# Attention in fp32 on one NeuronCore: scores in three PSUM banks with one exponential per head, maxima in four banks, new orders in the other stages

## The chip, the cores and the metric

The kernel runs on one core of a Trainium2 chip. The metric is the time of one execution in device microseconds (us). Five engines run beside one another, each with its own list of instructions, and meet at semaphores: PE (TensorE, matrix products), ACT (ScalarE, functions), DVE (VectorE, element-wise work and reductions), POOL (GpSimd) and SP (SyncE), which here issues all the DMA transfers. PE writes its results to PSUM, which has 8 banks; one bank holds 512 fp32 columns for each of the 128 partitions. PE loads a block of weights first (the profile shows that as PEld) and then streams columns past it.

## The reference

```python
qkv = x @ Wqkv.T                      # x: 4 batches x 1024 tokens x 256
pf = scan(step, (mW1, mb1, mW2, mb2)) # 8 chunks: gradient, momentum, decay
mem_tok = mem_read(Q, pf)             # silu(Q @ W1.T + b1) @ W2.T + b2
tokens = concatenate([P, mem_tok, x]) # 16 + 1024 + 1024 tokens
q, k, v = split(tokens @ Wqkv_attn.T) # 16 heads of 16
attn = softmax(causal(q @ k.T / 4))   # over all tokens
y = gelu((attn @ v) @ Wo.T @ ffW1.T + ffb1) @ ffW2.T + ffb2
out = y[:, 16 + 1024:]
x1 = layernorm(x + out * mem_read(q_of(out), pf))
h = silu(lin(x1, w1)) * lin(x1, w2)   # 256 -> 1024
h = gelu(lin(h, h1)); h = gelu(lin(h, h2))
return layernorm(x1 + lin(h, w3))     # 1024 -> 256
```

Only the last 1024 tokens of each batch are queries; keys and values come from all three parts. The weights of `lin` are ternary values times a scale for each output.

## The kernel before, in words

Everything is fp32. Where a matrix product must be close to fp32, each operand is cut into a high and a low part of a shorter type, and three products are added up (hi by hi, hi by lo, lo by hi). ACT writes the high part and DVE subtracts it to get the low one, so most results pass PSUM, ACT, DVE.

**Scan, 0 to 214 us.** Eight dependent steps train the small memory network. Beside it, the weights of the gated network are loaded in slices, cut in two parts and stored; DVE looks whether any low part is not zero.

**Projections, 214 to 374 us.** Eight tiles of 512 tokens. For each, PE computes eleven groups in the order of `PROJ` (line 101): queries q0 and q1, keys of the tokens kx0 and kx1, the memory's hidden layer z, values vx0 and vx1, keys and values of the memory's tokens km0, km1, vm0, vm1 (products at L1093). They go to five banks in turn (0, 1, 2, 3, 7) by a `BankPlan` of 15 slots a tile, four of them empty (L103 to L109), so q0 of a tile waits until vm1 of the tile before has been read (by DVE, L1843). SP stores the results in DRAM. From tile 3 on, PE also computes row maxima of the first attention unit between groups (`EARLY`, L258), in banks 4 to 6, with DVE reducing them.

Behind the last tile stand, in PE's order: a 1-column product for the flag "some low part is not zero" (L1136; DVE L1854 to L1858), the turn of the first maxima (L1158, `turn_max`), twelve more maxima, and the first four pairs of scores.

**Attention, to 1625 us.** Sixteen units: one batch and four heads each. A unit has two halves of 512 queries. For each half it goes over blocks of 128 keys, 13 and 17 of them, 30 steps a unit (`unit`, L1204). Scores stand with the keys on the partitions. The softmax needs each query's maximum ahead of the exponential, so the maxima are computed apart: products with the queries on the partitions (120 chunks a unit, L1078), which DVE reduces (L1783, or L1780 with the causal mask). `turn_max` turns the finished maxima (at steps 8 and 23), ACT copies them (L1501), SP stores them as extra rows of the query stack (four small DMAs, `store_neg`), and the score product then subtracts them by itself.

At step b, PE issues the scores of block b + 2 (`AHEAD` = 2), in two pairs of heads (L1173), each pair into a pair of banks (0 and 1, or 2 and 3); maxima at three places (`PLACES`), after each pair and between the two parts of the values, in banks 4, 5, 6; and the values of block b (L1198, sums in bank 7), in two parts of 256 query columns. ACT takes a pair of heads in one exponential over two banks (L1511, 128x1024). `slot_free` (L1139) holds PE before a pair until the pair two before it has been taken. POOL clears what lies above the diagonal (L917) in the last blocks of a half. ACT copies the finished sums out (L1518).

**Mix, 1625 to about 1905 us.** Eight tiles of 512 tokens go through `Wo` and `ffW1` (one matrix, eight hidden parts f), the output o in two halves, the memory read z, its result r times o plus x, and a layer norm in two products, mean and var (with a matrix of 1/256). The order is written out by `mix_order` (L115); result n goes to bank n % 8 and waits for the reader of result n - 8. PE's products are at L1260 and, for o, L1283. DVE cuts (L1884), subtracts the mean (L1933), and prepares a later tile's sums (`invert_sums`, L1870); POOL then multiplies by them (L937).

**Gated network, about 1911 us to the end.** Two copies of the code stand there, with and without low parts of the weights; a branch on the flag (L1387 to L1390 on PE) chooses. The inputs of all three passes have the two-part form. First comes tile 0's first layer alone (u and w, `first_layer`, L1331), then tiles of g, h, d and the next tile's first layer (L1313). Weights of the first layer are in SBUF from early on (`ffw_first`); those of the others (`ffw_rest`, 8.7 MB) are loaded by SP in three transfers (L809 to L810) after the last tile of mix has let go of the space and x1 has been cut.

```python
    out = hidden(0, *range(KF))
    for i in range(NT):
        out += [("o", i, 0)] + ([("var", i - 1, 0)] if i else []) + [("o", i, 1)]
        out += hidden(i + 1, 0, 1) + [("z", i, 0)] + hidden(i + 1, 2, 3, 4)
        out += [("r", i, m) for m in range(KD)] + hidden(i + 1, 5, 6, 7) + [("mean", i, 0)]
```

Of the kernel before, what the change touches and what calls it, by code (L numbers as in the profile page):

```python
# [17 lines left out]
FF = 1024  # L18
# [40 lines left out]
class BankPlan:  # L59
# [6 lines left out]
    def __init__(self, owners, slots, banks=8, names=None):  # L66

        self.owners, self.banks, self.names = owners, banks, names or range(banks)
        assert slots % banks == 0 and len(owners) == slots
        self.per = {e: sum(o == e for o in owners) for e in ("act", "dve")}  # L70
        self.used = sum(o is not None for o in owners)

    def bank(self, slot):
        return self.names[slot % self.banks]
# [29 lines left out]
PROJ_BANKS = (0, 1, 2, 3, 7)  # L104
EARLY_FROM, EARLY_SLOTS = 3, range(1, 9)
PROJ_SLOTS = len(PROJ)
PROJ += [None] * (-len(PROJ) % len(PROJ_BANKS))
PROJ_PLAN = BankPlan([n and ("act" if n.startswith("vx") else "dve") for n in PROJ], len(PROJ), len(PROJ_BANKS), PROJ_BANKS)
PROJ_HI = [n for n in PROJ if n and not n.startswith("v")]  # L109
# [25 lines left out]
MIX_CUT = [sum(x[0] in "foz" for x in MIX[:n + 1]) for n in range(len(MIX))]  # L135

# [70 lines left out]
MAX_BANKS = 3  # L207
# [14 lines left out]
PLACES = 3  # L222


def score_slots():

    slots = []
    for b in range(BLOCKS_UNIT):
        for ti in range(HALVES):
            if TURN_STEP[ti] == b:  # L230
                slots.append(("turn", 1 - ti, ti, None))
        slots += [("scores", (b + AHEAD) // BLOCKS_UNIT, (b + AHEAD) % BLOCKS_UNIT, pair) for pair in range(GROUP // PAIR)]
    return slots


SLOTS = score_slots()
assert len(SLOTS) % 2 == 0
SLOT_OF = {x[0:1] + x[2:]: i for i, x in enumerate(SLOTS)}
# [28 lines left out]
def build(nc, xT, WqkvT, Wq, param0, PT, WaT, mix_w0, ffw0, cols0, x_tile, out_tile):  # L267
# [16 lines left out]
    with ctx:  # L284
# [99 lines left out]
        mix_w = [sb(f"mix_w_{p}", [P, MIX_W], F32R) for p in ("hi", "lo")]  # L384
        mem_w = [sb(f"mem_w_{p}", [P, D], F32R) for p in ("hi", "lo")]
# [27 lines left out]
        sb("mix_pad", [P, 3072])  # L413
# [15 lines left out]
        x1_p, a_p = (parts(n, k) for n, k in (("x1", KD), ("a", KF)))  # L429
# [3 lines left out]
        ffw_rest = sb("ffw_rest", [P, SLICES, AT_W1], F32R)  # L433
# [6 lines left out]
        ffw_lo_p = [sb(f"ffw_lo_p{n}", [P, KF, P], F32R) for n in range(2)]  # L440
# [51 lines left out]
        f1_ps = [ps[:, 4 + n % MAX_BANKS, :] for n in range(KD * FF // TILE)]  # L492
# [4 lines left out]
        sc_ps = [ps[:, 2 * n:2 * n + 2, :] for n in range(2)]  # L497
        mx_ps = [ps[:, 4 + n, :] for n in range(MAX_BANKS)]
        chunk_ps = {c: mx_ps[e % MAX_BANKS] for e, c in enumerate(MAX_CYCLE)}
        nt_ps = [sc_ps[SLOT_OF[("turn", ti, None)] % 2][:, 0, :] for ti in range(HALVES)]  # L500
        po_ps = ps[:, 7, :]

        def score_ps(b, pair):
            return sc_ps[SLOT_OF[("scores", b, pair)] % 2]
# [36 lines left out]
        any_ready, any_sum, general_ready = sem("any_ready"), sem("any_sum"), sem("general_ready")  # L541
# [19 lines left out]

        F1_AFTER = EARLY_FROM - 1
# [8 lines left out]
        def _(sp):  # L571
# [59 lines left out]
            def store_tile(b, half, last, first_unit=False):  # L631
# [10 lines left out]
                if i == 0:  # L642
# [3 lines left out]
                    sp.dma_start(f1_in[:, :, :].rearrange("p k n -> p (k n)"), mix_w0[:, KD * D:KD * D + KD * FF]).then_inc(f1_loaded, 16)  # L646
                if i == F1_AFTER + 1:
                    sp.wait_ge(f1_copied, KD * FF // TILE)
                    sp.dma_start(f1_dram, f1_st[:, :, :].rearrange("p k n -> p (k n)")).then_inc(f1_stored, 16)
# [10 lines left out]
                sp.wait_ge(proj_dve, PROJ_PLAN.read_out(i, PROJ.index("q1"))[1])  # L660
                for part in range(2):
                    sp.dma_start(rows(q_dram[part], at), q_st[part][:, :, :].bitcast(F32)).then_inc(proj_stored["q"], 16)
                sp.wait_ge(proj_dve, PROJ_PLAN.read_out(i, PROJ.index("kx1"))[1])
# [3 lines left out]
                sp.wait_ge(proj_act, PROJ_PLAN.read_out(i, PROJ.index("vx1"))[1])  # L667
                sp.dma_start(*heads_of(vx_st, b, 1 + T // P + at // P)).then_inc(proj_stored["vx"], 16)

                sp.wait_ge(proj_dve, PROJ_PLAN.read_out(i, PROJ.index("km1"))[1])  # L670
                for part in range(2):
                    sp.dma_start(rows(k_dram[part], P + at), km_st[part][:, :, :].bitcast(F32)).then_inc(proj_stored["km"], 16)
                sp.wait_ge(proj_dve, PROJ_PLAN.read_out(i, PROJ.index("vm1"))[1])
# [25 lines left out]

            for half in range(HALVES):  # L700
                store_tile(0, half, False)
# [6 lines left out]
            def store_neg(u, ti, par):  # L708

                sp.wait_ge(negT_copied, HALVES * u + ti + 2)  # L710
                for hl in range(GROUP):
                    first = HEAD_ROWS * (hl % 2) + CONST
                    sp.dma_start(q_stack[par][first:first + COMB + 1:COMB, hl // 2, ti * TILE:(ti + 1) * TILE].bitcast(F32),
                                 neg_row[2 * hl:2 * hl + 2, :].bitcast(F32)).then_inc(neg_stored[ti], 16)

            store_neg(0, 0, 0)
            for n in N_PROJ:
                sp.wait_ge(proj_stored[n], 16 + 16 * N_PROJ[n] * NT)
            sp.wait_ge(slice_stored, 16 + 32 * SLICES)
            load_v(0)  # L720
# [73 lines left out]
            for i in range(NT):  # L794
                if i + 2 < NT:
                    next_o(i + 2)
                if i:
                    store_x1(i - 1)
# [3 lines left out]
            sp.wait_ge(x1_stored, 16 * NT)  # L802


            sp.wait_ge(o_lo, NT)
            sp.dma_start(o_in, tile(x1_tiles, 0)).then_inc(x1_loaded, 16)
# [152 lines left out]
        def _(pe):  # L959
# [275 lines left out]
            for e in range(EARLY_END, MAX_START):  # L1235
                max_entry(0, 0, e)
# [822 lines left out]
```

## Time and profile before

| what | us |
|---|---|
| median of 3 timed runs (2595.97, 2599.88, 2600.16) | 2599.88 |
| the profiled execution | 2595.38 |
| its span in the profile | 2593.6 |
| PE busy | 2458.1 (95%) |
| PE loading weights | 1476.5 (57%) |
| DVE busy | 1661.2 (64%) |
| ACT busy | 1482.5 (57%) |
| POOL busy | 242.2 (9%) |

An engine's busy time is the union of its instructions' bars. PE takes up the next matmul before the last one has left it, so its bars overlap, and a bar can hold a wait: a busy share near 100% does not mean that PE could do no more. The granted clock of PE is given in the profile as a share of full speed. The profiled execution is one of the faster ones, 4.5 us under the median of the three.

### The profile page before, as it was taken

Reading aid. Unit: us, or ns where it says so; the run is one execution under the profiler, and the core shown is the slowest. Engines: PE = TensorE matmul, PEld = TensorE weight load, DVE = VectorE, ACT = ScalarE, POOL = GpSimd, SP = SyncE. Lnnn points to the kernel's source line nnn. Section 1 sums busy time; section 2 is a strip of 40 time slices with the busy share of each in tenths; the row PEclk is TensorE's granted clock in tenths of the full one; section 3 lists DMA queues with packets and bytes.
Section 4 is the critical chain, followed back from the end, with each engine's and each line's share of the span. In section 5 each row is a group of like instructions: output and inputs, shape, how many; then the busy total and the mean of one; then the engine's idle time right before and its main releaser. Section 6 shows DMA issues by size and latency. Waiting matters only on the chain. (4 is left out here: it accounts for less than half of the span.)

```text
span 2593.6 us, 41900 instructions
## 1 busy us (share of the span) xinstructions
PE 2458.1 (95%) x15862; PEld 1476.5 (57%) x15862; DVE 1661.2 (64%) x3236; ACT 1482.5 (57%) x1921; POOL 242.2 (9%) x332
## 2 busy tenths in 40 slices
PE   7898989999999999999999999988979999999998
PEld 4556654444444444444444443666658888888886
DVE  3555677888888888888888884677533343423432
ACT  3433337667767667667667678666644444434442
POOL 5120000110110110110110102111100000000000
PEclk9999989999999999999999999999989999999999
DMA  4557851111011111011111011211040000000000
GB/s 168 202 224 251 298 217 47 57 54 55 26 37 57 57 53 57 14 49 57 57 53 57 10 53 42 92 59 65 33 187 3 22 24 24 8 16 24 24 16 8
DMA packets 80349, 185.58 MB, mean 72 GB/s; under 512 B 11506, under 2 KB 31474, under 8 KB 73458
## 3 DMA queue, kind: packets, MB, share of 16 engines
q1 hardware_dynamic: 80180, 183.32, 20.0%
q8 instruction: 107, 1.75, 0.3%
q14 instruction: 62, 0.51, 0.1%
HBM read 106.72 MB, written 76.04 MB: 70 GB/s over the span
## 5 line engine op out<-in xcount | busy, mean ns | idle before, releaser
L1511 ACT ACTIVATE probs<-ps 128x1024 f32<-128x1024 f32 (+3 forms) x960 | 848.6, 938 | 335.7 <-PE ps L1173 335.4
L1783 DVE TENSOR_REDUCE cmax<-ps 128x1 f32<-128x512 f32 (+4 forms) x1408 | 734.9, 570 | 152.1 <-PE ps L1078 145.5
L1078 PE MATMUL ps<-k_stack,q_stack 64*128 64x512 f32 (+4 forms) x1920 | 553.3, 423 | 21.2 <-DVE cmax L1780 8.5
L1198 PE MATMUL ps<-probs,v_aug 128*32 128x256 f32 (+2 forms) x6656 | 542.6, 400 | 0.1
L1078 PEld LDWEIGHTS ps<-k_stack,q_stack 64*128 64x128 f32 x1920 | 266.3, 184 | 326.2 <-DVE cmax L1783 151.7
L1173 PE MATMUL ps<-q_stack,k_stack 64*128 64x512 f32 (+2 forms) x1920 | 355.4, 426 | 14.5 <-ACT neg_row L1501 8.1
L1780 DVE CUSTOM_DVE_ANT_0 masked<-ps,mask_qk 128x512 bf16<-128x512 f32 x512 | 331.9, 686 | 43.3 <-PE ps L1078 42.2
L1173 PEld LDWEIGHTS ps<-q_stack,k_stack 64*128 64x128 f32 x1920 | 168.7, 185 | 187.9 <-ACT probs L1511 83.2
L1313 PE MATMUL ps<-a_hi,ffw_rest 128*128 128x512 f32 x640 | 251.9, 394 | 0.3 <-PEq L1340 0.3
L1663 ACT ACTIVATE full<-ps,cols 128x512 f32<-128x512 f32 x128 | 88.4, 691 | 281.2 <-PE ps L1313 281.2
L1313 PE MATMUL ps<-a_lo,ffw_rest 128*128 128x512 f32 x640 | 249.1, 389 | 0.0
L1198 PEld LDWEIGHTS ps<-probs,v_aug 128*32 128x32 f32 x6656 | 132.7, 108 | 204.3 <-issue 186.7
L917 POOL TENSOR_SCALAR_AFFINE_SELECT probs<-probs 128x256 f32<-128x256 f32 x256 | 103.4, 410 | 1107.4 <-ACT probs L1511 1105.0
L1313 PE MATMUL ps<-b_hi,ffw_rest 128*128 128x512 f32 x512 | 199.2, 389 | 0.0
L1313 PE MATMUL ps<-b_lo,ffw_rest 128*128 128x512 f32 x512 | 199.2, 389 | 0.0
L1971 DVE TENSOR_TENSOR a_lo<-full,a_hi 128x512 fp32r<-128x512 f32 x64 | 44.3, 692 | 177.5 <-ACT a_hi L1664 177.5
L1971 DVE TENSOR_TENSOR b_lo<-full,b_hi 128x512 fp32r<-128x512 f32 x64 | 44.3, 692 | 157.0 <-ACT b_hi L1664 157.0
L1313 PEld LDWEIGHTS ps<-a_hi,ffw_rest 128*128 128x128 f32 x640 | 120.2, 188 | 27.1 <-issue 2.1
L1313 PEld LDWEIGHTS ps<-a_lo,ffw_rest 128*128 128x128 f32 x640 | 120.2, 188 | 26.4 <-issue 1.7
L1313 PE MATMUL ps<-x_hi,ffw_first 128*128 128x512 f32 x256 | 103.7, 405 | 7.5 <-issue 7.1
L1313 PEld LDWEIGHTS ps<-b_hi,ffw_rest 128*128 128x128 f32 x512 | 96.1, 188 | 19.9
L1313 PEld LDWEIGHTS ps<-b_lo,ffw_rest 128*128 128x128 f32 x512 | 96.1, 188 | 19.9
(219 smaller groups left out, 2690.7 us busy)
## 6 DMA issues: line engine op xcount, KB each, us to landing
k_stack<-k_hi SPq DMA_DIRECT2D x32, 544.0 KB
ffw_in<-ffw SPq DMA_DIRECT2D x8, 1408.0 KB, 8.8
ffw_hi<-ffw_hi_st SPq DMA_DIRECT2D x8, 1408.0 KB, 4.8
ffw_lo<-ffw_lo_st SPq DMA_DIRECT2D x8, 1408.0 KB, 5.7
k_stack<-k_lo SPq DMA_DIRECT2D x16, 544.0 KB
v_in<-v_rows SPq DMA_DIRECT2D x16, 544.0 KB, 7.0
q_stack<-q_hi SPq DMA_DIRECT2D x32, 256.0 KB
ffw_rest<-ffw_hi SPq DMA_DIRECT2D x2, 4096.0 KB, 19.0
```

The source lines that it names most:

```text
L917: nc.gpsimd.affine_select(out=p_t, in_=p_t, compare_op=ALU.is_ge, fill=0.0, base=0, pattern=[[0, PAIR], [1, P]], channel_multiplier=-1).th ...
L1078: nc.tensor.matmul(chunk_ps[(ti, m)][:, 0:w], q_stack[par][rows, hl // 2, q0:q0 + P], k_stack[par][rows, hl // 2, first:first + w], start= ...
L1173: mm = nc.tensor.matmul(dst[:, at:TILE], k_stack[par][rows, pair, k * P:(k + 1) * P], q_stack[par][rows, pair, q0 + at:q0 + TILE], start=T ...
L1198: mm = nc.tensor.matmul(po_ps[VW * hl:VW * (hl + 1), at:upto], v_aug[par][:, k, VW * hl:VW * (hl + 1)], p_t, start=s == 0, stop=s == len(E ...
L1313: mm = nc.tensor.matmul(ps[:, plan6.bank(slot), :], w, x, start=k == 0, stop=k == len(pairs) - 1)
L1511: nc.scalar.activation(probs[:, n % NP_SLOTS, :, first:TILE], score_ps(b, pair)[:, :, first:TILE], ACT.Exp, scale=SCALE).then_inc(exp_done, 1)
L1663: nc.scalar.activation(full6[:, m % 2, :], p, ACT.Gelu, scale=scale[:, m:m + 1])
L1780: nc.vector.tensor_tensor_reduce(out=masked[:, hl % 2, 0:w], in0=chunk, in1=mask_qk[:, TILE - w:TILE], scale=1.0, scalar=-3e38, op0=ALU.ad ...
L1783: nc.vector.tensor_reduce(dst, chunk, AX.X, ALU.max).then_inc(max_taken, 1)
L1971: nc.vector.tensor_tensor(dst[1][:, m, :], full6[:, m % 2, :], dst[0][:, m, :].bitcast(F32), ALU.subtract).then_inc(ffn_dve, 1)
```

## The change

The banks and orders change; the arithmetic does not.

- **Attention.** Maxima get four banks (4, 5, 6, 3) and two places a step in place of three. The scores of a head get a bank of their own out of three (0, 1, 2) in one ring that runs through all units, with the turns of the maxima in it (`SCORE_RING`). ACT computes one exponential for each head (512 columns) and counts each. PE waits, before a pair of scores, until the heads three places earlier in the ring have been taken (`bank_free`). In a step the first pair of scores and its maxima stand before the values' first part, the second pair and its maxima between the two parts.
- **Projections.** A ring of the five banks runs through all tiles without empty slots (`Ring`, `PROJ_RING`), with the flag's product after tile 2 and the first turn of maxima after tile 6. `store_neg` of the first unit stands ahead of the last tile's stores on SP's queue; the first values are loaded at tile 3.
- **Into attention.** The first four pairs of scores alternate with two maxima each, four maxima follow; ACT loads the table of the exponential ahead of them, and waits for the stores of the projections piece by piece.
- **Mix.** `invert_sums` of a tile moves from hidden parts 1 and 5 to part 0 and to after z. The banks are shifted so that the gated network's first groups find theirs free.
- **Into the gated network.** The cut of x1's first tile moves to after the last o. The branch comes before the last z; r, mean and var of the last tile stand inside the gated network's first layer. The later layers' weights get three tensors of their own: the first is loaded once the last o is done, the other two once the last residual is done, and the store of the last x1 comes behind them.

```diff
-MAX_BANKS = 3
+MAX_BANKS, EARLY_BANKS = 4, 3
...
-PLACES = 3
+PLACES = 2
...
+def score_ring():
+    def scores(u, b):
+        return [("scores", u, b, hl) for hl in range(GROUP)]
+    out = [x for b in range(AHEAD) for x in scores(0, b)]
+    for u in range(UNITS):
+        for b in range(BLOCKS_UNIT):
+            out += [("turn", u + 1 - ti, ti) for ti in range(HALVES) if TURN_STEP[ti] == b and u + 1 - ti < UNITS]
+            after, x = divmod(b + AHEAD, BLOCKS_UNIT)
+            out += scores(u + after, x) if u + after < UNITS else []
+    return out
...
+SCORE_BANKS = 3
...
+class Ring:
+    def __init__(self, steps, reader, banks):
+        self.steps, self.banks = steps, banks
+        self.at = {x: n for n, x in enumerate(steps)}
+        self.readers = [reader(x) for x in steps]
+    def bank(self, *x):
+        return self.banks[self.at[x] % len(self.banks)]
+    def given(self, *x):
+        n = self.at[x]
+        return self.readers[n], self.readers[:n + 1].count(self.readers[n])
+    def before(self, *x):
+        n = self.at[x] - len(self.banks)
+        return self.given(*self.steps[n]) if n >= 0 else None
...
+def mix_bank(n):
+    return (n - (n == len(MIX) - 1) + 3) % 8
...
+            def bank_free(n):
+                n -= SCORE_BANKS
+                if n < 0:
+                    read_out(*PROJ_RING.given(*last_of[n + SCORE_BANKS]))
+                elif SCORE_RING[n][0] == "turn":
+                    _, u, ti = SCORE_RING[n]
+                    pe.wait_ge(negT_copied, HALVES * u + ti + 2)
+                else:
+                    _, u, b, hl = SCORE_RING[n]
+                    pe.wait_ge(exp_done, GROUP * (BLOCKS_UNIT * u + b) + hl + 1)
...
-                    for pair in range(GROUP // PAIR):
+                    def scores_and_maxima(pair):
                         after, x = divmod(b + AHEAD, BLOCKS_UNIT)
                         if not (after and last):
-                            slot_free(u, SLOT_OF[("scores", x, pair)], last)
                             scores(u + after, par ^ after, x, pair)
                         maxima(b, pair)
-                    values(u, par, b, lambda: maxima(b, 2))
+                    scores_and_maxima(0)
+                    values(u, par, b, lambda: scores_and_maxima(1))
...
             for b in range(AHEAD):
                 for pair in range(GROUP // PAIR):
-                    if b:
-                        pe.wait_ge(exp_done, 2 * (b - 1) + pair + 1)
-                    elif score_ps(0, pair) is sc_ps[SLOT_OF[("turn", 0, None)] % 2]:
-                        pe.wait_ge(negT_copied, 2)
                     scores(0, 0, b, pair)
+                    for _ in range(2):
+                        max_entry(0, 0, rest.pop(0))
+            for e in rest:
+                max_entry(0, 0, e)
...
-                    nc.scalar.activation(probs[:, n % NP_SLOTS, :, first:TILE], score_ps(b, pair)[:, :, first:TILE],
-                                         ACT.Exp, scale=SCALE).then_inc(exp_done, 1)
+                    for e in range(PAIR):
+                        nc.scalar.activation(probs[:, n % NP_SLOTS, e, first:TILE], score_ps("scores", u, b, PAIR * pair + e)[:, first:TILE],
+                                             ACT.Exp, scale=SCALE).then_inc(exp_done, 1)
...
+                if i == TURN_AFTER:
+                    ring_free(i, "turn")
+                    turn_into(first_nt_ps, 0)
...
-                    if 0 < i < NT - 1 and m in (1, 5):
-                        invert_sums(i + 1, 2 + m // 4)
+                    if 0 < i < NT - 1 and m == 0:
+                        invert_sums(i + 1, 2)
...
                     mix_low(kind, i, m, [t[:, 0, :] for t in hz_p], z_full)
+                    if i + 2 < NT:
+                        invert_sums(i + 2, 3)
...
+                mix_steps("z")
                 pe.wait_ge(first_loaded, 16)
-                first_layer(-1, 0, MEAN_AT)
-                skip(-1, FFN_MEAN, FFN_MEAN + 1)
-                first_layer(-1, MEAN_AT, KF)
+                pe.wait_ge(x1_lo, 1)
+                for m in range(KF):
+                    if m == MEAN_AT:
+                        skip(-1, FFN_MEAN, FFN_MEAN + 1)
+                    weighted(-1, f"u{m}", x1_p)
+                    if m == 0:
+                        mix_steps("r")
+                    if m == 1:
+                        mix_steps(("mean",))
+                    if m == 3:
+                        mix_steps(("var",))
+                    weighted(-1, f"w{m}", x1_p)
...
+            sp.wait_ge(mix_ready, MIX_AT[("o", NT - 1, KD - 1)] + 1)
+            load_rest(0)
...
+                sp.wait_ge(res_done, KD * NT)
+                load_rest(1)
+                load_rest(2)
```

## Rows read from the trace of the kernel before

**Rows 1.** Windows: start:end, length, busy us per engine (count), clock, DMA share, GB/s
```profile
214.00:374.50 160.50, 144.05 (x674) 104.27 (x672) 100.12 (x187) 59.48 (x96) 0.00 (x0) 0.97 0.73 260
390.70:1564.50 1173.80, 1149.94 (x9957) 507.12 (x9956) 991.03 (x2366) 823.65 (x963) 117.00 (x258) 1.00 0.14 46
1564.50:1625.00 60.50, 56.56 (x561) 23.53 (x559) 25.10 (x47) 50.78 (x61) 14.25 (x20) 1.00 0.16 47
1625.00:1884.60 259.60, 231.00 (x913) 173.08 (x908) 177.16 (x171) 168.92 (x263) 36.71 (x21) 0.97 0.18 62
1884.60:1928.60 44.00, 29.39 (x85) 18.93 (x85) 18.37 (x23) 16.26 (x26) 2.48 (x2) 0.74 0.66 250
1928.60:2593.60 665.00, 652.88 (x2816) 528.32 (x2816) 234.15 (x306) 280.39 (x424) 0.00 (x0) 0.99 0.05 18
```

**Rows 2.** Timeline, one attention step: start, length, engine, line, operation, count, [idle before <- releaser]
```profile
794.80 0.73 PE L1173 MATMUL ps<-q_stack,k_stack 64*128 64x512 f32 x4
...
795.34 1.94 ACT L1511 ACTIVATE probs<-ps 128x1024 f32<-128x1024 f32 x2 [0.75 <-PE ps L1173]
795.37 0.40 PE L1078 MATMUL ps<-k_stack,q_stack 64*128 64x512 f32 x2
...
795.69 0.64 PE L1198 MATMUL ps<-probs,v_aug 128*32 128x256 f32 x8
795.80 2.48 DVE L1783 TENSOR_REDUCE cmax<-ps 128x1 f32<-128x512 f32 x4 [1.05 <-PE ps L1078]
...
796.26 0.78 PE L1078 MATMUL ps<-k_stack,q_stack 64*128 64x512 f32 x2
...
797.54 0.74 PE L1173 MATMUL ps<-q_stack,k_stack 64*128 64x512 f32 x4
...
798.09 1.02 ACT L1511 ACTIVATE probs<-ps 128x1024 f32<-128x1024 f32 x1 [0.81 <-PE ps L1173]
```

**Rows 3.** Groups by shape, ACT, 600 to 1400 us: count | busy us, mean ns | idle before
```profile
L1511 ACT ACTIVATE probs<-ps 128x512 f32<-128x512 f32 x42 | 22.8, 596 | 27.5 <-PE ps L1173 27.5
L1511 ACT ACTIVATE probs<-ps 128x256 f32<-128x256 f32 x40 | 13.2, 382 | 26.5 <-PE ps L1173 26.5
```

**Rows 4.** Waits, 390.7 to 1564.5 us: engine, line <- releaser: total us, times, longest
```profile
PEld ps L1078 <- DVE cmax L1783: 138.9, 314, 1.6
```

**Rows 5.** Timeline, from the last projections to the first values
```profile
374.43 1.28 DVE L1843 TENSOR_TENSOR vm_st<-ps,v_bias 128x512 f32<-128x512 f32 x2
...
383.02 1.64 PE L1173 MATMUL ps<-q_stack,k_stack 64*128 64x512 f32 x4
...
385.71 5.76 ACT L1511 ACTIVATE probs<-ps 128x1024 f32<-128x1024 f32 x6
...
386.79 1.71 PE L1173 MATMUL ps<-q_stack,k_stack 64*128 64x512 f32 x4 [2.12 <-ACT probs L1511]
...
390.68 1.08 PE L1198 MATMUL ps<-probs,v_aug 128*32 128x512 f32 x4
```

**Rows 6.** Waits of the projections, 214 to 374.5 us
```profile
PE ps L1093 <- DVE vm_st L1843: 10.2, 6, 2.7
```

**Rows 7.** Waits of the mix stage, 1625 to 1884.6 us
```profile
PE ps L1260 <- ACT sq L1630: 13.9, 6, 2.3
```

**Rows 8.** Timeline, a tile of the mix stage, DVE
```profile
1699.17 1.75 DVE L1870 RECIPROCAL mix_in<-mix_in 128x256 f32<-128x256 f32 x1
...
1705.99 1.28 DVE L1933 TENSOR_TENSOR dev<-res,ps 128x512 f32<-128x512 f32 x2
```

**Rows 9.** The branch's line: duration ns min/median/max, first and last start us
```profile
L1390 PEldq COMPARE_BRANCH  x1: 6062/6062/6062, 1905.1 to 1905.1; - x1
```

**Rows 10.** Timeline, last z of mix and first product of layer g
```profile
1884.64 2.07 PE L1260 MATMUL ps<-k_stack,memz_hi 128*128 128x512 f32 x4 [2.79 <-DVE k_stack L1884]
...
1928.59 0.47 PE L1313 MATMUL ps<-a_hi,ffw_rest 128*128 128x512 f32 x1 [0.30 <-PEq L1340]
```

**Rows 11.** DMA issues: count, KB each, median us from issue to landing
```profile
ffw_rest<-ffw_hi SPq DMA_DIRECT2D x2, 4096.0 KB, 19.0
```

More of the change, by code:

```diff
@@ L73, in bank @@
     def bank(self, slot):
-        return self.names[slot % self.banks]
+        return slot % self.banks
     def ready(self, i, slot):
@@ L221 @@
 TURN_LAG = 1
-PLACES = 3
[L225 to L238, printed above, removed]
+PLACES = 2
[8 more added lines that the diff above has]
+            out += scores(u + after, x) if u + after < UNITS else []
+    return out
+SCORE_RING = score_ring()
+SCORE_AT = {x: n for n, x in enumerate(SCORE_RING)}
+SCORE_BANKS = 3
 def pair_cut(e):
@@ L427, in build @@
         sb = sb_in(ctx)
-        x1_p, a_p = (parts(n, k) for n, k in (("x1", KD), ("a", KF)))
+        x1_p = parts("x1", KD)
+        ffw_lo_p = [sb(f"ffw_lo_p{n}", [P, KF, P], F32R) for n in range(2)]
+        a_p = parts("a", KF)
         act_u = sb("act_u", [P, 2, TILE])
@@ L1302, in group @@
                 def group(i, slot, pairs, lo_at=None, inputs=None):
+                    if isinstance(i, int) and i < 0 and slot < FFN_U + 8:
+                        x = max(n for n in range(len(MIX)) if mix_bank(n) == plan6.bank(slot))
+                        pe.wait_ge(given[MIX_READER[x]], MIX_GIVEN[x])
                     e, n = plan6.bank_free(i, slot)
@@ L1589, in _, with squares_of, standard @@
             load_table(ACT.Gelu_apprx_tanh)
-            for kind, i, m in MIX:
+            def squares_of(i):
+                act.wait_ge(dev_done, KD * (i + 1))
+                for k in range(KD):
+                    nc.scalar.activation(sq[:, k, :], dev[:, k, :], ACT.Square).then_inc(sq_done, 1)
+            def standard(i):
+                load_table(ACT.Sqrt)
+                p = mix_psum("var", i, 0)
+                if i:
+                    act.wait_ge(rstd_done, i)
+                nc.scalar.activation(std[:, :], p, ACT.Sqrt, bias=eps_col[:, :]).then_inc(mix_act, 1)
+                load_table(ACT.Silu if i == NT - 1 else ACT.Gelu_apprx_tanh)
+            for kind, i, m in MIX[:MIX_END + 1]:
                 if kind == "f":
@@ L1650, in first_layer @@
                         hi(m - 1)
-                    if m == MEAN_AT and squares:
-                        squares()
+                    if m in between:
+                        between[m]()
                 hi(KF - 1)
```

339 lines of the change are left out of this document (170 added, 169 removed).

## The prediction, made before the changed kernel was run

> **What bounds the kernel now.** I read the engine shares by stretch first [rows 1]. The reader is to see that one stage, attention, takes 1173.8 of 2593.6 us from its first values to the start of the last unit: fifteen units of 78.25 us, and that TensorE (PE) is busy there for 1149.94 us with the clock at full, VectorE (DVE) for 991 and ScalarE (ACT) for 824. Then the timeline of one step of the thirty in a unit [rows 2]: four score matmuls at 794.80, two maxima at 795.37, the values' first part at 795.69, two maxima at 796.26, the values' second part, and the next step at 797.54, 2.74 us later. Two maxima that run side by side last 0.40 us (795.37); those at 796.26 last 0.78, so the second started 0.38 late. DVE explains it: its four reductions of this step run on end from 795.80, (2.48 - 0.68) / 3 = 0.60 apart, and with three banks the fourth maximum waits until the first has been taken. The waits say the same over the stage: 138.9 us of weight loads of maxima held up by a reduction [rows 4]. So "98% busy" is not a full PE: matmul bars overlap and cover the wait.
>
> The Trainium skill, "Trainium Kernel Development and Optimization", Performance Expectations, says that matmul busy time is a bad measure of distance from peak, because matmuls are pipelined. The trace agrees: 138.9 us of waits lie inside a stage shown 98% busy. Were the busy row taken at its word, attention could give back 1173.8 - 1149.94 = 24 us at most; that is a rival below.
>
> **The change part by part.**
>
> *Maxima in four banks, two per half step.* A pair finds both banks free if the pair two half steps earlier was taken. DVE takes a pair in 0.43 (start to first reduction, 795.37 to 795.80) + 0.68 + 0.60 = 1.71 us; two half steps will be over 2.2. The wait goes. What is late next is not DVE: 991 / 15 = 66 us a unit.
>
> *New order in a step.* Half a step becomes: two scores, two maxima, one values part. From rows 2: four scores last 0.73 and a side-by-side pair 0.40, so the second pair starts 0.33 after the first, and the maxima 0.57 - 0.33 = 0.24 after that. Maxima to values: 0.32. A values part to what follows: 0.57 (795.69 to 796.26). Sum 0.24 + 0.32 + 0.57 = 1.13 us for PE.
>
> *Scores in three banks, one exponential per head.* Before, ACT could hold one pair of banks while PE filled the other. Now the next pair needs the bank of the previous pair's first head. That makes a loop: scores to exponential 0.54 (794.80 to 795.34), one head of 512 columns 0.596 [rows 3], its end to the next scores 0.06 (385.71 + 1.02 = 386.73 to 386.79 [rows 5], 1.02 as at 798.09 in rows 2). Sum 1.19 us, just above PE's 1.13: so a half step is 1.19 and a step 2.38, and PE, DVE and ACT are all near it. ACT itself has room: pairs of 512-wide exponentials take 22.8 / 21 = 1.09, thus 0.49 apart, 0.98 for two heads against 1.94 - 1.02 = 0.92 for a pair in one, 60 x 0.06 = 4 us more on 824 / 15 = 55 us a unit.
>
> *A unit.* Eighteen ordinary steps: 18 x 2.38 = 42.8. Two steps whose new scores are 256 wide (exponential 0.382 [rows 3], loop below PE's pace) 2.1 each and two of 384 at 2.2: 8.6. Two turns of the maxima, whose bank must pass through ACT before it is free: about 0.7 each on top, 1.4. Eight steps have undivided values; there maxima of one half sit close to the next scores and the loop counts alone: per half 2.1 + 2.38 + 2.38 + 3.2 = 10.1, where 3.2 holds the copy of the finished output, now queued on ACT behind exponentials that come later, with the values behind it on PE. That is 20.2, dearer than now. Total 73.0; 0.5 more for collisions with DVE at 90%: 73.5, so -4.75 a unit, -71 over fifteen. The last unit has no maxima of a next one; it runs at 60.5 [rows 1], and there the 1.19 loop is a loss: 17 steps of its second half at some 2.2 instead of (60.5 / 2) / 17 = 1.78, about 7, and 1 in the first half. Attention: -63. Bounds: -100 (latency 0.43 from score to exponential where maxima precede: unit 71) and +10 (no gain but the last unit's loss).
>
> *Projections in a ring.* q0 of a tile waits now for the reading of vm1, the last thing of the tile before: 10.2 us over six tiles [rows 6]. In the ring it waits for vx1, long read. Next late is the cut of x, on DVE ahead of those reads. -8, with part of the clock's 3% there. Bounds -2 and -13.
>
> *Into attention.* From the last projections (374.43) to the first values (390.68) it takes 16 us now: the flag's sum, the turn, twelve maxima alone, then scores at 383.02, and a table load before the first exponential [rows 5]. Flag, turn, the store of negatives on SP's queue (four DMAs ahead of tile 7's stores) and load of values go to earlier tiles, beside projections that run anyway; scores interleave with maxima. First scores at about 375.4 (after the vm reads), four pairs by 1.19 to 380.2, DVE's twelve maxima to 375.8 + 12 x 0.6 = 383, PE some three ahead: values at about 381.5. -9. Bounds -3 and -11.
>
> *Mix.* Before "var", PE waits for squares in six tiles, 13.9 us [rows 7]. The chain starts at DVE's reciprocal at 1699.17, which precedes the last hidden parts, the cut of o and the deviations at 1705.99 [rows 8]; it moves to after z, four hidden parts and the residual earlier. That removes the gaps; but GpSimd's product then runs beside other DVE subtractions, ahead of the residual: I give back 1 us a tile. Clock 0.97 there [rows 1] is 7.8 us of lost full-speed time, of which half goes with the gaps: -12. Bounds -4 and -20.
>
> *Into the gated network.* 1884.64 to 1928.59 [rows 10] holds 76 matmuls at 652.88 / 2816 = 0.232 (rows 1) and 8 fp32 ones at twice that: 21 us of work in 44, with the clock at 0.74. The first layer now fills the waits of the last mix tile. The branch, 6.06 us [rows 9], was behind the last "var"; now it stands ahead of z, begins at 1884.64 - 2.79 = 1881.85 at the latest, covers z's existing wait and delays it by 3.3 to 1887.9. Then 21 of work, 3 of waits (z's cut, residual, Sqrt tables between Silu) and 2.6 of lower clock (0.26 of 44, 11.4, is lost now; I keep under a quarter of it): 1914.5. -14. The first 4 MB of weights, 19 us from issue to landing [rows 11], leave at 1882: in time. Bounds -4 and -21.
>
> The Trainium skill, "Advanced Engine Details and Errata", Control Flow Timing, prices a compare-and-branch at about 108 ns; the trace's 6.06 us differs, and the measurement decides. By the page's figure the sum would be 3.3 lower.
>
> Sum: 63 + 8 + 9 + 12 + 14 = 106 off 2595.4 us, the profiled run's own time (span 2593.6 plus 1.8): 2489. The three timed runs have a median of 2599.9, so I say 2490. The rest (scan, gated network 665 us) is untouched.
>
> **Rivals.**
> 1. *Attention gives nothing.* Either PE is as full as its row says, or what four maxima banks give, three score banks take: the half step ends at 1.3. For it: all three loops are within 10% of each other, with one pair of scores in flight, so any delay stops ACT. Against: the stall at 796.26 is DVE latency and not load. Time: 2595 - 43 + 8 = 2560; by the busy row's 24 us, 2536.
> 2. *Slower.* PE reaches the scores behind maxima that still wait for DVE, and the loops add: 1.19 + 0.38 = 1.57 a half step, 22 x 0.76 = 16.7 us more a unit, 90.2. Then 2595 + 15 x 12 + 8 - 43 = 2740. It decides from a unit of 78.25 + 35 / 15 = 80.6, a half step of 1.35. Against: DVE's lag grows by only 0.02 a pair (1.21 against 1.19), and 0.5 us of it is free.
> 3. *More.* PE idles before scores, the loop falls to 1.13: 44 x 0.06 = 2.6 us less a unit, 2450, and 2440 with the better ends of the other stages.
> 4. *The other orders give nothing* (the branch, and 8 MB of weights in front of the last store): attention and some 10 us, 2523.
>
> **How the numbers follow.** A measurement tells 0.2%, 5 us, from no change. Forecast (2465 to 2515) 0.54; rival 3 (below 2465) 0.14; rival 4 and half gains (2515 to 2545) 0.14; rival 1 (2545 to 2590) 0.10; no change 0.02; rival 2 (slower) 0.06. So faster 0.92, same 0.02, slower 0.06. The range 2445 to 2550 leaves about 0.07 below and 0.13 above.
>
> **What would show it.** In the changed profile: a step of 2.3 to 2.45; maxima waiting for DVE under 40 us; waits of scores for exponentials grown to become PE's largest; exponentials 512 wide of 0.59, ACT busy up by some 60 us; first values near 381; no wait of q0 for vm; no six waits for squares; the first gated layer beginning right after z, with "r", "mean" and "var" inside it. Wrong would be: a step over 2.6, or PE waiting for the next unit's loads, which a faster unit needs sooner.

## The result, and the profile after

The changed kernel takes 2555.19 us (median of four runs, 2549.34 to 2560.77) against 2599.99 before (now four runs too): a ratio of 0.9831, 95% interval 0.9806 to 0.9857. The profiled run is the fastest of the four, 2549.34 us, 46 below the profiled run of before. Forecast were 2490 and a gain of 106. So the direction is right and the size is not: the medians differ by 45 us, and the time lies 5 above the top of the range, 2550.

The windows of the changed kernel, in the columns and (but for the first) at the borders of [rows 1], show where. The borders are the first projections, the last ones, the first values, the start of the last unit, the end of the values, the last z, the first product of layer g and the end.

```profile
213.30:362.10 148.80, 141.49 (x680) 102.85 (x678) 99.98 (x190) 61.36 (x99) 1.09 (x1) 0.99 0.79 284
362.10:370.40 8.30, 5.16 (x24) 2.49 (x24) 7.63 (x15) 5.07 (x10) 0.00 (x0) 1.00 0.76 277
370.40:1533.20 1162.80, 1071.61 (x9959) 422.67 (x9958) 999.87 (x2371) 927.58 (x1863) 117.69 (x258) 0.99 0.15 49
1533.20:1607.80 74.60, 63.80 (x561) 22.71 (x561) 24.72 (x46) 58.27 (x117) 14.62 (x20) 0.93 0.14 44
1607.80:1852.90 245.10, 226.07 (x911) 171.25 (x908) 176.34 (x172) 169.52 (x263) 36.41 (x21) 0.99 0.20 66
1852.90:1881.50 28.60, 23.51 (x85) 16.43 (x85) 17.92 (x22) 15.51 (x26) 2.80 (x2) 0.95 0.92 349
1881.50:2547.60 666.10, 653.99 (x2816) 528.72 (x2816) 234.90 (x307) 280.25 (x424) 0.16 (x1) 0.99 0.06 19
```

| stage | before | after | difference | forecast |
|---|---|---|---|---|
| up to the first projections | 215.7 | 213.3 | -2.4 | 0 |
| projections | 158.8 | 148.8 | -10.0 | -8 |
| into attention | 16.2 | 8.3 | -7.9 | -9 |
| attention, 15 units | 1173.8 | 1162.8 | -11.0 | -71 |
| attention, last unit | 60.5 | 74.6 | +14.1 | +8 |
| mix, to the last z | 259.6 | 245.1 | -14.5 | -12 |
| last z to layer g | 44.0 | 28.6 | -15.4 | -14 |
| layer g to the end | 665.0 | 666.1 | +1.1 | 0 |

Every stage outside attention came out within 3 us of its forecast: the four with a gain gave 47.8 where 43 was forecast. Attention, which held 63 of the 106, gave 3 us away. These are single traces. The first row shows no gain of the change: in the changed kernel and the nine of the experiments, whose scans are the same, the first projection starts anywhere from 213.3 to 216.0.

In attention the wait that was to go did go. The waits of the changed kernel in its 15 units (engine, line, releaser: us in total, times, longest) no longer hold a weight load of maxima that waits for a reduction [rows 4: 138.9 us]; for DVE, one matmul of maxima waits, once. What stands at the head of PE's waits is the scores' (L1242) for exponentials (L1615):

```profile
PEld ps L1242 <- ACT probs L1615: 442.7, 838, 1.7
ACT probs L1615 <- PE ps L1242: 225.9, 822, 1.9
...
PE ps L1242 <- ACT probs L1615: 77.3, 214, 0.7
...
PE ps L1144 <- DVE cmax L1886: 0.2, 1, 0.2
```

PE waits for ACT 838 times and ACT for PE 822 times: each for the other, in turn. That is what a loop with one pair in flight looks like. Its round is read in the timeline of one half step:

```profile
846.18 0.50 PE L1242 MATMUL ps<-q_stack,k_stack 64*128 64x512 f32 x2
...
846.48 0.43 PE L1144 MATMUL ps<-k_stack,q_stack 64*128 64x512 f32 x2
846.71 1.08 ACT L1615 ACTIVATE probs<-ps 128x512 f32<-128x512 f32 x2 [0.19 <-PE ps L1242]
...
846.84 0.64 PE L1267 MATMUL ps<-probs,v_aug 128*32 128x256 f32 x8
...
847.42 0.21 PEld L1242 LDWEIGHTS ps<-q_stack,k_stack 64*128 64x128 f32 x2 [0.43 <-ACT probs L1615]
847.46 0.50 PE L1242 MATMUL ps<-q_stack,k_stack 64*128 64x512 f32 x2
```

Scores at 846.18, exponentials at 846.71, next scores at 847.46: 1.28 us, and so (1.27 to 1.29) for 465 of 650 half steps in 560 to 1400 us. The first of the two exponentials lasts 0.596 (the mean of 998 in the groups by shape), so it ends at 847.31, and the next scores start 0.15 later. The prediction had 0.06 there. This is what lies in between, in the view of one source line, that of the wait in `bank_free`:

```profile
L1220 PEldq EVENT_SEMAPHORE  x959: 51/51/51, 364.1 to 1605.5; - x192
```

959 instructions of 51 ns that do nothing but wait, on PE's weight queue, one for nearly every pair of scores. In this half step it starts at 847.35, 0.04 after the exponential's end, and ends at 847.40; the weight load follows at 847.42. The kernel before has 31 of them in front of its scores (L1167), at most one for each half of a unit.

### The profile page after: what moved, and what is told of

The parts are those of the page before. It is cut to its first block and busy times, and to the rows that moved or that the text cites. A ratio compares the mean times of both kernels' runs of the same rounds, so it can differ in the third digit from the quotient of the medians.

```text
span 2547.6 us, 43801 instructions
## 1 busy us (share of the span) xinstructions
PE 2368.3 (93%) x15862; PEld 1383.2 (54%) x15862; DVE 1667.9 (65%) x3236; ACT 1593.6 (63%) x2882; POOL 243.4 (10%) x332
## 5 line engine op out<-in xcount | busy, mean ns | idle before, releaser
L1615 ACT ACTIVATE probs<-ps 128x512 f32<-128x512 f32 (+3 forms) x1920 | 960.4, 553 | 246.9 <-PE ps L1242 243.3
L1242 PE MATMUL ps<-q_stack,k_stack 64*128 64x512 f32 (+2 forms) x1920 | 465.2, 469 | 96.0 <-ACT probs L1615 88.6
L1242 PEld LDWEIGHTS ps<-q_stack,k_stack 64*128 64x128 f32 x1920 | 202.5, 184 | 515.3 <-ACT probs L1615 479.9
L1144 PE MATMUL ps<-k_stack,q_stack 64*128 64x512 f32 (+4 forms) x1920 | 383.9, 365 | 6.4 <-DVE cmax L1886 5.0
L1392 PE MATMUL ps<-a_hi,ffw_h 128*128 128x512 f32 x512 | 202.2, 395 | 1.8 <-DVE full L2062 1.8
L1392 PE MATMUL ps<-a_lo,ffw_h 128*128 128x512 f32 x512 | 199.3, 389 | 0.0
L1392 PE MATMUL ps<-b_hi,ffw_h 128*128 128x512 f32 x512 | 199.2, 389 | 0.0
L1392 PE MATMUL ps<-b_lo,ffw_h 128*128 128x512 f32 x512 | 199.2, 389 | 0.0
L1392 PEld LDWEIGHTS ps<-a_hi,ffw_h 128*128 128x128 f32 x512 | 96.1, 188 | 23.6 <-issue 3.6
L1392 PEld LDWEIGHTS ps<-a_lo,ffw_h 128*128 128x128 f32 x512 | 96.1, 188 | 21.5 <-issue 1.7
L1392 PEld LDWEIGHTS ps<-b_hi,ffw_h 128*128 128x128 f32 x512 | 96.1, 188 | 19.9
L1392 PEld LDWEIGHTS ps<-b_lo,ffw_h 128*128 128x128 f32 x512 | 96.1, 188 | 19.9
L1392 PE MATMUL ps<-x_hi,ffw_first 128*128 128x512 f32 x256 | 103.2, 403 | 1.8 <-ACT std L1699 1.7
```

The lines of the kernel that those rows point to most:

```text
L1144: nc.tensor.matmul(chunk_ps(cycle, e)[:, 0:w], q_stack[par][rows, hl // 2, q0:q0 + P], k_stack[par][rows, hl // 2, first:first + w], start ...
L1242: mm = nc.tensor.matmul(dst[:, at:TILE], k_stack[par][rows, pair, k * P:(k + 1) * P], q_stack[par][rows, pair, q0 + at:q0 + TILE], start=T ...
L1392: mm = nc.tensor.matmul(ps[:, plan6.bank(slot), :], w, x, start=k == 0, stop=k == len(pairs) - 1)
L1615: nc.scalar.activation(probs[:, n % NP_SLOTS, e, first:TILE], score_ps("scores", u, b, PAIR * pair + e)[:, first:TILE], ACT.Exp, scale=SCA ...
```

## The experiments

Nine kernels were run. All changes are against the changed kernel, unless told otherwise. The kernel before was timed beside each of them, with medians of 2595.9 to 2598.7 us, so a few us between two kernels' medians mean little; the ratios are to these.

**One wait in place of two.** `scores` calls `bank_free` for both heads of a pair, so it waits for two counts of the same semaphore, of which the later includes the earlier.

```diff
-                for e in range(PAIR):
-                    bank_free(SCORE_AT[("scores", of, b, PAIR * pair + e)])
+                ring = [SCORE_AT[("scores", of, b, PAIR * pair + e)] for e in range(PAIR)]
+                if ring[0] >= SCORE_BANKS and all(SCORE_RING[n - SCORE_BANKS][0] == "scores" for n in ring):
+                    ring = ring[1:]
+                for n in ring:
+                    bank_free(n)
```

> The changed kernel, with one wait in place of two ahead of a pair of scores: only for the later of the two heads whose banks it takes (both are counted by one semaphore, so the later count includes the earlier). Theory A: in the changed kernel the late one of the two waits stands in an instruction of its own ahead of the weight load, so that from the end of the first head's exponential to the next scores it takes 0.144 us in place of 0.055; the loop is 0.53 + 0.60 + 0.144 = 1.28 us, the half step read. Without it 1.19: a step 2.38 in place of 2.56, a unit 73 to 74 in place of 77.3, time 2549 - 15 x 4 - 4 = about 2485. Rival B: the half step of 1.28 is not that loop but three engines that share one pair of scores; the wait costs nothing and the time stays at 2549. Rival C: the loop gets shorter, but PE or DVE takes over at once: step 2.45 to 2.55, time 2510 to 2540.

Measured: 2504.99 us, ratio to before 0.9648 (0.9627 to 0.9670), 50 below the changed kernel. The first row is the same source line, of whose waits 64 are left; the windows are the 15 units and the last one; then a stretch of the timeline.

```profile
L1220 PEldq EVENT_SEMAPHORE  x64: 51/51/51, 369.8 to 1522.5; - x64
```

```profile
376.40:1496.00 1119.60, 1046.86 (x9957) 401.85 (x9956) 988.86 (x2369) 928.14 (x1864) 117.81 (x258) 1.00 0.15 51
1496.00:1567.10 71.10, 62.91 (x561) 21.29 (x561) 24.65 (x46) 58.26 (x117) 15.03 (x20) 0.93 0.14 46
```

```profile
863.30 0.19 PEld L1245 LDWEIGHTS ps<-q_stack,k_stack 64*128 64x128 f32 x2 [0.41 <-ACT probs L1618]
863.30 0.50 PE L1245 MATMUL ps<-q_stack,k_stack 64*128 64x512 f32 x2
863.40 0.19 PEld L1144 LDWEIGHTS ps<-k_stack,q_stack 64*128 64x128 f32 x2
863.63 0.40 PE L1144 MATMUL ps<-k_stack,q_stack 64*128 64x512 f32 x2
...
863.96 0.64 PE L1270 MATMUL ps<-probs,v_aug 128*32 128x256 f32 x8
...
864.53 0.50 PE L1245 MATMUL ps<-q_stack,k_stack 64*128 64x512 f32 x2
...
865.72 0.50 PE L1245 MATMUL ps<-q_stack,k_stack 64*128 64x512 f32 x2
```

A unit falls from 1162.8 / 15 = 77.5 to 74.6 us. Rival B, that the loop does not set the pace, is out. Some half steps now last 1.19 (864.53 to 865.72, with a pair of maxima of 16 columns in it), as theory A said, with 0.053 from the exponential's end to the next scores. But more of them, 275 against 193 of those of full width in 560 to 1400 us, last 1.23 (863.30 to 864.53). There the exponential ended 0.09 before the scores, so they did not wait for it, and PE's own order takes up the time: scores to maxima 0.33, maxima to values 0.33, values to the next scores 0.57. So theory A has the cause, and rival C the rest: past the loop, PE's own pace is close behind. The time lies between A's 2485 and C's 2510.

**The same two waits, in the other order.**

```diff
-                for e in range(PAIR):
+                for e in reversed(range(PAIR)):
                     bank_free(SCORE_AT[("scores", of, b, PAIR * pair + e)])
```

> The changed kernel with the same two waits ahead of a pair of scores, written in the other order: the late one first, so that it is the one that the weight load itself carries, and the early one stands in the instruction ahead. Theory A, in its form that only the place of the late wait counts: as with one wait, about 2485. In its other form, that any second instruction with a wait costs 0.09 us: as the changed kernel, 2549. Rival B: 2549 too; with the run of one wait the two are told apart.

Measured: 2504.48 us, ratio 0.9649 (0.9631 to 0.9667), as with one wait, although the waiting instructions are still there (this kernel's row of the same line):

```profile
L1220 PEldq EVENT_SEMAPHORE  x927: 51/51/1172, 364.9 to 1560.4; - x186
```

So it is not their number that costs, but which of the waits stands in them. In the traces, of the two waits in a row the one written last goes into the separate instruction. In the changed kernel that was the late one: in 560 to 1400 us the separate instruction starts 0.04 after an exponential's end, and the weight load only after it has ended. Written the other way round, the early count stands in it, it mostly starts some 0.7 us ahead of the scores, and the late count rides on the weight load itself. The Trainium skill, "Perfetto Trace Analysis", Identifying Dependency Chains, says that instructions which wait on several engines may get such instructions ahead of them; here two counts of one semaphore of one engine were enough.

**The attention of before, in the changed kernel.** Pairs of banks, one exponential for a pair, three banks and three places for maxima, the old order of a step (the ring now counts pairs of banks):

```diff
-MAX_BANKS, EARLY_BANKS = 4, 3
+MAX_BANKS, EARLY_BANKS = 3, 3
...
-PLACES = 2
+PLACES = 3
...
-SCORE_BANKS = 3
+SCORE_BANKS = 2
...
-                    values(u, par, b, lambda: scores_and_maxima(1))
+                    scores_and_maxima(1)
+                    values(u, par, b, lambda: maxima(b, 2))
```

> The changed kernel with the attention stage of before: scores of two heads in a pair of banks and one exponential over both, maxima in three banks at three places of a step, the old order in a step; projections, handover, mix and gated network as changed. If the accounting by stage is right (attention 1237.4 us changed against 1234.4 before, all of the gain elsewhere), this is 3 us faster than the changed kernel: 2546, with attention at 1234. If the gain of attention is there but hidden in a shifted border of stages, it is slower than the changed kernel by 10 us or more.

Measured: 2543.85 us, ratio 0.9796 (0.9778 to 0.9815), faster than the changed kernel by 11 us in the medians and by 4 in the profiled spans. Its two windows:

```profile
373.70:1543.10 1169.40, 1146.64 (x9954) 503.43 (x9953) 989.64 (x2366) 823.07 (x964) 116.24 (x258) 1.00 0.14 48
1543.10:1603.40 60.30, 57.13 (x563) 23.98 (x562) 25.31 (x47) 51.10 (x61) 14.47 (x20) 1.00 0.15 48
```

Attention takes 1229.7 us here and 1237.4 in the changed kernel. All of the measured gain is outside attention; the new attention, as written, costs some 8 us in these windows, of which 4 are left in the spans (first values come 3 later here). Why the old attention takes 4.6 us less here than in the kernel before, 1234.3, is open.

**More banks in the last unit.** One wait, and from the point at which the last unit's maxima are done, scores go round seven banks (`last` is the place of the last unit's turn of maxima in the ring):

```diff
+        if n == last + 1:
+            order = [3, 4, 5, 6] + order
...
-            return ps[:, SCORE_AT[x] % SCORE_BANKS, :]
+            return ps[:, SCORE_BANK[SCORE_AT[x]], :]
```

> One wait as in the first run, and in the last unit, once its maxima are done, scores use the four banks of the maxima too (seven in turn). Theory A: the last unit's loss (74.6 us changed against 60.9 before) is the same loop, with nothing beside it to hide it: with seven banks the last unit goes to about 60, ACT's pace, some 10 us below the first run: about 2475. If the last unit is held by something else (its clock is 0.93 in the changed kernel), it stays near 70.

Measured: 2495.97 us, ratio 0.9608 (0.9585 to 0.9631), the fastest kernel of this study, ahead of the kernel before by 4% and of the changed one by 59 us. The last unit's window:

```profile
1495.90:1558.10 62.20, 58.00 (x561) 20.62 (x561) 24.68 (x46) 55.12 (x117) 14.95 (x20) 0.97 0.16 48
```

71.1 falls to 62.2, against 60.5 before, so three banks were most of what the last unit still lost with one wait. PE waits less there, and its granted clock is 0.97 in place of 0.93. Expected were about 60 for the unit and 2475 in all; most of the missing 21 us is the first run's own miss.

**Four banks for scores, three for maxima.** On top of one wait:

```diff
-MAX_BANKS, EARLY_BANKS = 4, 3
+MAX_BANKS, EARLY_BANKS = 3, 3
...
-SCORE_BANKS = 3
+SCORE_BANKS = 4
```

> One wait as in the first run, and the banks dealt out the other way: four for scores (0 to 3), three for maxima (4 to 6), still two maxima in each half step. Theory A says that the loop of one pair in flight ends the half step with three score banks (1.19 to 1.23 us in the first run). With four, the next pair waits for a head that lies one pair further back, and the loop is gone; what is left is PE's 1.13 us, or a loop of the maxima (a pair needs the bank of the first maximum of the pair before: 0.43 + 0.68 + 0.06 = 1.17, at DVE's pace of 1.21 for two). Expected: half step 1.2, unit 73 to 74.5, last unit near 61; total 2490 to 2500 against 2505 with one wait and three score banks. If DVE's latency counts as in the kernel before (fourth maximum late by 0.38), half step 1.35 and total 2560.

Measured: 2543.71 us, ratio 0.9797 (0.9779 to 0.9815), 39 above the same kernel with the banks dealt as in the change. The forecast of this run falls, and its last clause (half step 1.35, 2560) is nearer: the half steps are 1.29 on average, and the waits of maxima for DVE are back (15 units).

```profile
PEld ps L1144 <- DVE cmax L1889: 63.0, 134, 0.8
PEld ps L1144 <- DVE cmax L1886: 33.5, 61, 0.8
...
PE ps L1144 <- DVE cmax L1889: 18.0, 57, 0.3
PE ps L1144 <- DVE cmax L1886: 15.3, 44, 0.5
```

130 us in sum, against one wait of 0.2 in the changed kernel. (The kernel before had these two lines too: 138.9 [rows 4] and 45.3 for masked chunks, 184 in sum.) So the fourth bank is what ends these waits, and with one wait ahead of the scores three banks for scores and four for maxima are the better deal by 39 us.

**The old plan of the projections' banks.** Empty slots fill each tile up to 15:

```diff
-        out += [(i, name) for name in PROJ]
+        out += [(i, name) for name in names] + [(i, f"pad{n}") for n in range(15 - len(names))]
```

> The changed kernel, with the projections' banks in the old plan: 15 slots a tile, so that q0 of a tile waits for vm1 of the tile before. By the stages, the projections took 148.8 us changed against 158.8 before. If the ring did that, they take 157 to 159 here, and the total is 8 to 10 us above the changed kernel (2549 in the profiled run): 2557 to 2559. If it was the moved store, flag or turn, the time stays within 3 us of the changed kernel.

Measured: 2563.91 us, ratio 0.9872 (0.9856 to 0.9889), 8.7 above the changed kernel. Projections take 159.2 us again, against 148.1 to 153.0 in the nine kernels with the ring, and the wait of [rows 6] is back:

```profile
PE ps L1166 <- DVE vm_st L1945: 9.8, 6, 2.7
```

**The old place of the reciprocals.**

```diff
-                    if 0 < i < NT - 1 and m == 0:
-                        invert_sums(i + 1, 2)
+                    if 0 < i < NT - 1 and m in (1, 5):
+                        invert_sums(i + 1, 2 + m // 4)
...
-                    if i + 2 < NT:
-                        invert_sums(i + 2, 3)
```

> The changed kernel, with the reciprocals of a later tile's sums back at hidden parts 1 and 5. By the stages, mix (end of the values to the last z) took 245.1 us changed against 259.5 before. If the moved reciprocals are the cause, the waits for squares come back (six times 2.3, 14 us) and mix takes about 258 to 260: total 2562. If the end of the stage (branch, weights, banks) made the difference, mix stays at 245.

Measured: 2568.42 us, ratio 0.9881 (0.9863 to 0.9899), 13 above the changed kernel. Mix takes 260.8 us, and the six waits of [rows 7] are back; this one edit is the whole gain of the stage.

```profile
PE ps L1333 <- ACT sq L1692: 14.0, 6, 2.3
```

**The end of mix ahead of the gated network.**

```diff
-                mix_steps("z")
+                mix_steps(("z", "r", "mean", "var"))
```

with ACT's and DVE's shares of it moved ahead of the first layer too.

> The changed kernel, with r, mean and var of the last tile of mix ahead of the gated network's first layer, not between its groups; the branch stays ahead of z, and the weights are loaded as early. From the last z to layer g it took 28.5 us changed against 44.0 before. Theory: the interleaving hides some 8 to 11 us of waits (r for the cut of z, mean for the residual, var for squares) and the branch some 3: here 37 to 40 us, total 2558 to 2560. Rival: the gain is the branch and the earlier weights; here within 3 us of 28.5.

Measured: 2557.50 us, ratio 0.9837 (0.9821 to 0.9854): 2 us above the changed kernel in the medians, which the spread of the runs does not tell from nothing. The window from the last z to layer g:

```profile
1860.40:1892.80 32.40, 25.14 (x85) 16.67 (x85) 18.17 (x23) 15.90 (x26) 3.02 (x2) 0.85 0.94 352
```

32.4 us, not 37 to 40: the rival is nearer, though its 28.5 within 3 is missed too. Of the 15.4 us the interleaving gives 3.8; the other 11.6 are there without it. Most of them lie behind "var", where the branch stood. The first layer (L1392, L1313 before) now starts right behind the products of "var"; the first two lines are this run's, the last two the kernel before's:

```profile
1875.56 1.99 PE L1333 MATMUL ps<-sq,mean_w 128*128 128x512 f32 x4 [2.56 <-ACT sq L1686]
1876.98 0.80 PE L1392 MATMUL ps<-x_hi,ffw_first 128*128 128x512 f32 x1
```

```profile
1900.72 3.47 PE L1260 MATMUL ps<-sq,mean_w 128*128 128x512 f32 x4 [2.56 <-ACT sq L1619]
...
1911.34 0.77 PE L1313 MATMUL ps<-x_hi,ffw_first 128*128 128x512 f32 x1 [7.15 <-issue]
```

That is 1.4 us in place of 10.6, or 9.2 of the 11.6. For the rest there is the granted clock, 0.85 here and 0.74 before. No run moved the branch alone.

**Maxima ahead of scores in each half step.** On top of the fastest kernel:

```diff
+                        maxima(b, pair)
                         if not (after and last):
                             scores(u + after, par ^ after, x, pair)
-                        maxima(b, pair)
```

> The kernel with one wait and more banks in the last unit (median 2496, half steps of 1.19 and, more often, 1.23 us), with the two maxima ahead of the two scores in each half step. Theory D: a half step of 1.23 is PE's own pace: a pair of matmuls right behind values takes 0.336 us to what follows, where a pair behind another pair takes 0.235, because its weights are not loaded ahead; prediction's 0.24 for the scores was the other case. If so, with the maxima behind the values it is they that take 0.336, the scores then 0.24 to 0.33, and the half step is 1.13 to 1.23; the loop of scores and exponentials gets shorter, as the scores' weights are loaded ahead (score to exponential 0.43 in place of 0.54, loop 1.08). Unit 70 to 74.4, time 2430 to 2496. Rival: PE stands behind the maxima when DVE is late, and the scores with it: some half steps of 1.3 and more, unit over 75, time over 2505.

Measured: 2505.75 us, ratio 0.9643 (0.9627 to 0.9659), 10 above the fastest kernel. The shorter loop shows (32 of 518 half steps of full width take 1.08, none in the fastest kernel), and PE's pace is at the slow end of what theory D allows: 0.569 from values to maxima, 0.337 from maxima to scores, 0.327 from scores to values, 1.23 in sum (medians over 560 to 1400 us). So a pair that follows values takes 0.34 to the next pair, whichever it is. The rival takes the gain, with 75.1 us a unit: scores now stand behind maxima that wait for DVE (L1162).

```profile
PEld ps L1162 <- DVE cmax L1909: 204.5, 466, 1.7
```

## Why the prediction was wrong, step by step

- **Maxima in four banks: right.** The wait fell from 138.9 us to nothing, and with one bank fewer such waits are back.
- **The loop of scores and exponentials: the right mechanism, one term mis-sized.** Scores to exponential was 0.53 (0.54 forecast), the exponential 0.596 (0.596), its end to the next scores 0.145 (0.06). The 0.06 was read from a kernel with a single wait there [rows 5]. The change puts two in front of each pair, and the prediction did not ask what a second one costs. At 1.28 in place of 1.19 the half step loses 0.09; with the late wait on the weight load the kernel is 50 us faster. This is the step that failed: by the windows it holds 47 of the 66 us that attention fell short of the forecast (1237.4 against 1190.7 with one wait).
- **PE's half step: mis-sized, and hidden behind the loop.** 1.13 was forecast, 1.23 is measured. The prediction took 0.24 from scores to maxima as what is left of 0.57 after the first pair's 0.33. But in [rows 2] the 0.33 belongs to the first pair after the values and the 0.24 to the second, and in the new order each pair of scores follows values. Seen at 0.33 + 0.33 + 0.57, the half step of 1.23 could have been read from the rows of before. With one wait the ordinary steps last 2.45 on average and not 2.38; eighteen of them are 1.2 us, which fits 74.6 us a unit in place of 73.5. Attention then takes 1190.7 us in place of the forecast 1171.3.
- **The last unit: right in kind, too small.** +14.1 against +8. One wait gave 3.5 of it back; the other 10.6 went almost whole (8.9) with more banks, so they are the loop of three banks that the prediction had, sized too small. The clock is 0.93 in both, against 1.00 in [rows 1]; what that costs by itself no run shows.
- **Projections, into attention, mix: right** (-10.0, -7.9, -14.5 against -8, -9, -12), the first and the last shown by taking the edit back. Into attention rests on the windows alone; no run took it back.
- **Into the gated network: right in size (-15.4 against -14), not in its parts.** The interleaving, told first, gives 3.8. The branch lasts 3.49 us now, not 6.06 [rows 9], and the 3.3 by which it was to delay z did not come: it is over before PE has started the last product of o (1849.78), and z waits 2.78 for DVE's cut, as in [rows 10]. Without that term the forecast for the stretch is 26.6 us, and it took 28.6; so part of the agreement is luck. By the Trainium skill, "Advanced Engine Details and Errata", Control Flow Timing, a compare-and-branch takes about 0.108 us; both measurements stand far from it.

The branch's row:

```profile
L1484 PEldq COMPARE_BRANCH  x1: 3492/3492/3492, 1846.1 to 1846.1; - x1
```

Of the rivals, the first came nearest: a half step ending at 1.3 and 2560 us. Its reason, that three score banks take what four maxima banks give, holds for the kernel as written (loop 1.28), but not as a bound: with the waits in the other order the same banks give 50 us more. The chance given to it, 0.10, was too small, as the forecast's three paces (1.13 for PE, 1.19 for the loop, 1.21 for DVE) lay within 7% of each other, and a miss of 0.09 in any one was enough.

What stays open: what the long steps of a unit are made of. With one wait, most of the thirty last 2.38 to 2.46 us, but steps 7 and 22, ahead of the turns of the maxima, 2.95, and steps 0 and 13, which begin a half, 3.25 and 3.34 (mean distance of their scores in the trace). The prediction's 0.7 more for a turn and 3.2 for a half's long step are near these sizes, but no run took them apart.

## What to carry to other kernels

When a change adds a second wait in front of an instruction that lies on a loop, look at which of the two comes late: have the late one ride on the instruction itself, or drop the earlier one if the later count includes it. Take the gap between two operations from a place in the trace with the same neighbour before them, not only the same operations. And when several paces lie within some per cent of each other, the range must hold the case that each of them is the one mis-sized.

## What the runs showed of the hardware

- A separate waiting instruction is in the profile with 51 ns, but on the path it costs 0.09 us: from an exponential's end to the next scores it takes 0.145 with the late wait in it and 0.053 without, in the half steps of 1.19. Where its count is reached early, it costs nothing that these runs could measure (2504.48 against 2504.99 us).
- A pair of 64-row matmuls that follows matmuls of values (32 columns of weights each) takes 0.336 us to the next such pair; one that follows another pair takes 0.235 to the next pair, but 0.326 where values come next. The Trainium skill, "TensorE: Matmul & The Clock Gate", Step-by-step: what each phase is for, describes weight loads that are pulled ahead of running matmuls where their row groups do not conflict, or where they go to the background weight buffer. The traces agree in part: with one wait, the weight load of a pair behind another is 0.23 ahead of its matmul (863.40 and 863.63), but that of a pair behind values starts with its matmul (863.30). The rows alone do not tell the two apart, as values take all 128 rows and a pair takes 64 twice; the cause is open.
- PE's busy share fell from 1149.94 / 1173.8 = 98% to 1071.61 / 1162.8 = 92% in the 15 units, while a unit got shorter by only 0.7 us. The matmuls are the same, so 78 us of the busy time before were not needed for them, and the share says little on what a stage can gain.
